# Moved pieces in the attention bodies of a transformer block with a mixture of experts, with counts by a scan

## The chip, the cores and the metric

One core of one Trainium2 chip runs the whole block in one launch. The metric is the device time of one execution in microseconds (us). The kernel is bound by one core alone; nothing is exchanged with other cores.

## The reference

The input x has 8 sequences of 512 tokens with 128 channels. Two blocks follow one another, each of the form x + layernorm(block(layernorm(x))).

```python
xn = rms_norm(x, ln1_w)
q, k, v = xn @ Wq, xn @ Wk, xn @ Wv          # 16 heads of 8
q = q * rsqrt(sum(q*q) + eps); k = k * rsqrt(sum(k*k) + eps)
attn = (q k^T + rel_bias[bucket]) * scale     # causal, keys strictly before the query
y = softmax(attn) @ v @ Wo + x
z = relu(rms_norm(y, ln2_w) @ W1) @ W2        # 128 -> 512 -> 128
attention block returns z + y

probs = softmax(x @ router_w.T)               # 8 experts, the 2 best
h = silu(x @ gate_w[e].T) * (x @ up_w[e].T)   # 352 wide
expert block returns sum over the 2 best of probs * (h @ down_w[e].T)
```

Everything is in float32 (the kernel splits q and k into three bfloat16 parts for the scores).

## The kernel before, in words

Each engine runs a program of its own, and semaphores tie the programs together. The attention stage is a loop over bodies b = 0 to 7, one for each sequence. A body has 20 units n: 4 groups of 4 heads, and in each group 5 units u = n % 5. In unit n TensorE makes score matmuls into one of two PSUM buffers (`scores`), ScalarE takes their exp (`exp_unit`), and VectorE or GpSimd multiplies the result by a table of exponentials of the bias: VectorE takes u = 0, 2 and 4, GpSimd u = 1 and 3; in groups 1 to 3 of the bodies 3, 5 and 7 VectorE takes u = 1 as well (`takes`). u = 2 and 3 are the middle multiplies, two instructions each (lines 445 and 446). TensorE then multiplies by the values: `pv01` at unit 4 of the group, `pv23` and `pv4` at units 1 and 2 of the next group. Scores of unit n need the exp of unit n - 2.

Around this frame lie pieces of other sequences, in order written by hand. For each engine a dictionary (`PE_AT`, `ACT_AT`, `DVE_AT`, `POOL_AT`) names the unit in which the engine issues each piece; the second dictionary of each serves the bodies 8 and 9, in which no scores are left and tiles of the expert stage run. The function `due` reads the numbers of the preparing pieces: a number from 0 to 19 is a unit of the body before the one that the piece prepares, a negative number -k is unit 20 - k of the body before that. The other numbers are units of the body after the sequence's own attention (pieces of b - 1) or two after it (routing of b - 2). In a unit an engine first does its share of the frame and then its pieces, in the order of the loop's lines.

- Preparing: ScalarE normalizes x (`xar`), TensorE transposes it (`xt`) and makes q and k in two halves (`qk0`, `qk1`) and v (`val`); ScalarE copies each out of the PSUM bank M0 and squares q and k into SQ. VectorE sums the squares over each head (`norm_sums`, line 1322), ScalarE makes seeds of the inverse roots (`seed`), VectorE improves them (`norm1`) and applies them (`norm2`). TensorE transposes q and k (`turn0`, `turn1`), ScalarE copies the first bfloat16 part, TensorE takes it off (`peel`), ScalarE copies the next (`part`, `half`, `last`). SP writes the parts to DRAM and reads them back in the layout of the scores, which must be there when the body begins. GpSimd scales half of the values (`far`).
- After the attention: ScalarE copies the outputs out (`out0`, `out1`), TensorE transposes them (`o0`, `o1`), VectorE divides, TensorE multiplies by Wo (`yt`, `wo`), VectorE adds the residual XA, a layernorm of x that ScalarE makes (`xa`, line 1052, four activations), then the two layers (`zt`, `h0` to `h3`, `ffn_a`, `ffn`), with inverse roots by GpSimd (`yroot`, `aroot`, `xroot`), and on VectorE `astat`, `ln`, `xstat`, `xb`. The matmul pieces of this chain share two PSUM banks by turns (`uses`, `bank1`); each waits until the piece two before it was drained.
- Routing, for two sequences at a time, in the odd bodies from 3 on: `rx` and `logits` in every body, then on VectorE the two best experts (`top2`, `top2b`), on TensorE the running counts (`count`: one matmul by a triangle and eight by ones, lines 826 and 829), on ScalarE `rexp`, on VectorE `shares` and `place`, which give every token its row. The table of expert tiles (`tab0` to `tab2`) is made in bodies 5, 7 and 9. GpSimd then scatters the token rows to DRAM, eight pieces `sc0` to `sc7` of two indirect DMAs each (line 1752); numbers over 19 are units of the next body.

From unit 14 of body 6 on, TensorE and ScalarE also transpose and copy the experts' weights (lines 843 and 429). The expert stage has 71 tiles of 128 token rows; the first 40 run within bodies 8 and 9, and tile 40 needs the scatters of the last two sequences. GpSimd scatters each tile's results (`put`). A last stage adds the two results of a token, normalizes and stores.

## Time and profile before

| | us |
|---|---|
| median of 3 runs | 595.92 (592.88 to 596.0) |
| the profiled execution's own time | 595.37 |
| its span, first to last instruction | 593.6 |
| TensorE busy | 529.6 (89% of the span) |
| ScalarE busy | 396.9 (67%) |
| VectorE busy | 376.4 (63%) |
| GpSimd busy | 350.6 (59%) |

The profile was taken of one execution. Times are from the span's start. A line such as L862 is a line of the kernel. A row of a timeline gives an instruction's start, its length, engine, line, operation, tiles and shapes; xN merges N in a row, and a bracket tells how long the engine was idle before it and what ended that. PE is TensorE, PEld its weight loads, DVE VectorE, ACT ScalarE, POOL GpSimd. TensorE's matmuls are pipelined, so the length of one reaches beyond the start of the next; the distance between starts is what one costs. The granted clock was full through the attention stage.

### The profile page before, as it was taken

To read this page: it belongs to the slowest core of one execution; us is meant where nothing else is said; L and a number is where in the kernel's file an instruction comes from. 1 tells how busy PE (TensorE), PEld (TensorE's weight loads), DVE (VectorE), ACT (ScalarE), POOL (GpSimd) and SP (SyncE) were. 2 spreads that over 40 slices of the span, in tenths; PEclk is the share of its full clock that TensorE was granted. 3 is DMA by queue.
4 is the path that set the end of the run, shared out by engine and by line. 5 is a ranking of instruction groups with operands and counts; after the bars stand their busy time and mean duration, and the time that the engine had idled before them with its cause. 6 is when DMAs were issued, how large, how long until landed. Compare 5 with 4: busy or idle time off the path is not lost.

```text
span 593.6 us, 14582 instructions
## 1 busy us (share of the span) xinstructions
PE 529.6 (89%) x4947; PEld 388.9 (66%) x4947; DVE 376.4 (63%) x1087; ACT 396.9 (67%) x884; POOL 350.6 (59%) x453
## 2 busy tenths in 40 slices
PE   6989899999899899999899899999899499999980
PEld 5655456556566456555455566889889499999930
DVE  6824583964975956996947786636765155555247
ACT  3488989888978788868788786654544145555425
POOL 6103636545538885356876358488678875465534
PEclk9999999999999999999999999999989789999985
DMA  7245323213214322222834621212122213321174
GB/s 197 77 134 155 107 94 116 68 45 108 81 37 131 103 74 79 81 89 82 206 99 139 145 57 43 63 52 69 55 62 60 73 40 88 82 65 33 33 283 142
DMA packets 47016, 55.62 MB, mean 94 GB/s; under 512 B 7376, under 2 KB 41056, under 8 KB 44784
## 3 DMA queue, kind: packets, MB, share of 16 engines
q1 hardware_dynamic: 42624, 45.76, 26.7%
q0 software_dynamic: 4320, 8.92, 4.6%
q8 instruction: 42, 0.69, 0.5%
q14 instruction: 30, 0.25, 0.1%
HBM read 36.27 MB, written 18.92 MB: 93 GB/s over the span
## 4 chain that ended last, share of the span: by engine, by line
PE 64%; DVE 15%; ACT 8%; issue 4%; DMA 3%; POOL 3%; another core or an unknown queue 2%; DVEq 1%; SPq 0%; ACTq 0%; POOLq 0%
PE SC L862 14%; PE OA L739 9%; PE OA L872 7%; PE M L777 5%; PE M L813 4%; PE SC L721 3%; ACT arena L1006 3%; PE SC L725 2%; PE M L634 2%; DVE SS L1322 2%; PE SC L731 2%; PE M L653 2%; PE M L843 1%; PE M L853 1%
## 5 line engine op out<-in xcount | busy, mean ns | idle before, releaser
L1006 ACT ACTIVATE arena<-SC 128x1024 f32<-128x1024 f32 x160 | 161.8, 1038 | 14.4 <-PE SC L726 11.8
L862 PE MATMUL SC<-arena 128*128 128x128 f32 (+1 forms) x852 | 109.5, 280 | 0.0
L862 PEld LDWEIGHTS SC<-arena 128*128 128x128 f32 (+1 forms) x852 | 102.2, 188 | 0.4 <-issue 0.3
L1752 POOL DMA_INDIRECT slots<-XBA,IDX x64 | 73.6, 1149 | 37.0 <-DVE IDX L1447 19.6
L739 PE MATMUL OA<-arena 128*32 128x256 f32 (+1 forms) x1536 | 88.9, 349 | 6.6 <-DVE arena L446 2.8
L1495 DVE TENSOR_TENSOR arena<-arena,SC 128x256 f32<-128x256 f32 (+1 forms) x142 | 43.7, 348 | 60.8 <-issue 24.0
L872 PE MATMUL OA<-arena 128*128 (+1 forms) x426 | 61.7, 282 | 12.1 <-issue 8.6
L739 PEld LDWEIGHTS OA<-arena 128*32 128x32 f32 x1536 | 39.2, 109 | 44.1 <-issue 22.9
L445 POOL TENSOR_TENSOR arena<-arena 128x512 f32<-128x512 f32 x32 | 42.7, 1336 | 36.2 <-ACT arena L1006 35.6
L872 PEld LDWEIGHTS OA<-arena 128*128 128x128 f32 (+1 forms) x426 | 54.8, 196 | 14.0 <-issue 14.0
L438 POOL TENSOR_TENSOR arena<-arena 128x512 f32<-128x512 f32 x23 | 31.2, 1356 | 48.8 <-ACT arena L1006 48.8
L1763 POOL DMA_INDIRECT ytok<-YSA,XGA x39 | 38.5, 988 | 33.6 <-ACT YSA L1109 27.3
L1103 ACT ACTIVATE arena<-SC 128x256 f32<-128x256 f32 (+1 forms) x142 | 38.6, 324 | 24.4 <-PE SC L862 20.9
L1355 DVE TENSOR_TENSOR arena<-arena 128x1024 f32<-128x1024 f32 x32 | 40.7, 1272 | 17.5 <-ACT arena L1006 17.5
L1503 DVE COPY arena<-arena 128x704 f32 x71 | 38.1, 537 | 16.7 <-issue 12.1
L438 DVE TENSOR_TENSOR arena<-arena 128x512 f32<-128x512 f32 x41 | 34.0, 832 | 18.9 <-ACT arena L1006 18.2
L1763 POOL DMA_INDIRECT ytok<-arena x32 | 32.6, 1019 | 20.4 <-ACT arena L1109 16.0
L725 PE MATMUL SC<-arena 72*128 72x384 bf16 x128 | 35.2, 329 | 6.8 <-ACT arena L1006 6.8
L721 PE MATMUL SC<-arena 72*128 72x512 bf16 x128 | 38.4, 381 | 2.3 <-ACT arena L1006 1.3
L445 DVE TENSOR_TENSOR arena<-arena 128x512 f32<-128x512 f32 x32 | 26.1, 815 | 18.3 <-ACT arena L1006 18.2
L1109 ACT ACTIVATE YSA<-OA,XGA 128x128 f32<-128x128 f32 x39 | 14.3, 368 | 30.6 <-PE OA L872 19.2
L1109 ACT ACTIVATE arena<-OA,arena 128x128 f32<-128x128 f32 x32 | 11.8, 368 | 31.6 <-PE OA L872 18.5
(254 smaller groups left out, 1088.2 us busy)
## 6 DMA issues: line engine op xcount, KB each, us to landing
arena<-parts SPq DMA_DIRECT2D x90, 192.0 KB
parts<-arena SPq DMA_DIRECT2D x16, 384.0 KB, 3.1
arena<-ytok SPq DMA_DIRECT2D x8, 512.0 KB, 6.5
XGA<-slots SPq DMA_DIRECT2D x39, 65.0 KB
arena<-slots SPq DMA_DIRECT2D x32, 65.0 KB
X<-in_L_attn_x SPq DMA_DIRECT2D x4, 512.0 KB, 5.1
out<-X SPq DMA_DIRECT2D x8, 256.0 KB, 2.5
arena<-parts SPq DMA_DIRECT2D x12, 96.0 KB
```

Of the source, the lines that this page charges most:

```text
L438: return eng.tensor_tensor(v, v, tab, ALU.mult)
L445: return [eng.tensor_tensor(a, a, TAB[:, h0:h0 + 3:2, P:3 * P], ALU.mult), eng.tensor_tensor(z, z, TAB[:, h0:h0 + 3:2, P:2 * P], ALU.mult)]
L721: mm = pe.matmul(s[:, 512 * i:512 * i + 512], KS[0:ROWS, h, 0:P], QS[0:ROWS, h, :], start=True, stop=True)
L725: pe.matmul(s[:, 512 * i:512 * i + 384], KS[0:ROWS, h, P:2 * P], QS[0:ROWS, h, P:4 * P], start=True, stop=True)
L739: mm = pe.matmul(OA[32 * j:32 * j + 32, q0:q0 + n], vals[:, t, 32 * h:32 * h + 32], probs(j), start=first, stop=last, skip_group_check=True)
L862: mm = pe.matmul(SC[0:n, r % 2, 512 * m + P * c:512 * m + P * (c + 1)], WSEL[s % 4][:, I * m + i0:I * m + i0 + n], XGT[r % 2], start=True, ...
L872: mm = pe.matmul(OA[:, 0:P], HTB[r % 2][0:n, P * c:P * (c + 1)], WALL[0:n, bass.ds(off + 2 * I + P * c, P)], start=c == 0, stop=c == NIC - 1)
L1006: act.activation(EB[u], SC[:, n % 2, :], ACT.Exp).then_inc(exp_done, 1)
L1355: dve.tensor_tensor(e, e, TAB[:, heads, P:3 * P], ALU.mult).then_inc(mul_dve, 1)
L1495: ins = dve.tensor_tensor(HTB[r % 2][0:k, c0:c1], SGB[r % 2][0:k, c0:c1], SC[0:k, r % 2, 512 + c0:512 + c1], ALU.mult)
L1752: pool.indirect_dma_start(out=slots_d.ap(), out_offset=bass.IndirectOffsetOnAxis(ap=IDX[b // 2 % 2][:, k, T * r + t:T * r + t + 1], axis=0 ...
L1763: pool.indirect_dma_start(out=ytok_d.ap(), out_offset=bass.IndirectOffsetOnAxis(ap=XG[r][:, D + 1:D + 2].bitcast(I32), axis=0), in_=YS[r], ...
```

## The change

The numbers in the dictionaries are set anew. Beside that, three pieces have a new form. `xa`, the residual's normalized x, is made in unit 14 of the sequence's own body, where it was made in unit 1 of the next. The sums of squares are two pieces, one for each half of q and k, in units 17 and 19 (`sums0`, `sums1`). For the counts, VectorE now makes the running sums over the eight blocks of tokens by one scan of 64 elements with a mask that restarts it for each expert; TensorE then needs one matmul by ones in place of eight. MM is stored with experts outside and blocks inside, so that the matmuls read it with a stride. Two memsets on GpSimd make the mask.

```diff
--- before.py
+++ after.py
@@ -40,13 +40,13 @@
 
 
 
-PE_AT = (dict(val=1, turn0=4, turn1=8, xt=-5, qk0=-4, qk1=-2, rx=3, logits=4, vsum=1, o0=3, o1=3, yt=5, wo=6, zt=7, h0=8, h1=9, h2=10, h3=10, ffn_a=12, ffn=13, count=6, peel00=5, peel01=6, peel10=9, peel11=10),
+PE_AT = (dict(val=2, turn0=4, turn1=8, xt=-5, qk0=-4, qk1=-2, rx=2, logits=4, vsum=0, o0=3, o1=3, yt=5, wo=6, zt=7, h0=8, h1=10, h2=10, h3=11, ffn_a=13, ffn=14, count=8, peel00=5, peel01=6, peel10=9, peel11=12),
     dict(rx=0, logits=1, vsum=0, count=3, o0=1, o1=2, yt=3, wo=5, zt=6, h0=7, h1=7, h2=7, h3=7, ffn_a=8, ffn=8))
-ACT_AT = (dict(val=2, seed=1, xt=-6, qk0=-5, qk1=-2, out0=12, out1=1, rx=2, rexp=6, yt=4, ysq=12, zt=7, h0=8, h1=9, h2=10, h3=10, xb2=3, part0=4, half0=4, last0=6, part1=8, half1=9, last1=10, xar=-7, xa=1),
-    dict(out1=0, rx=0, xb2=2, rexp=3, yt=4, zt=6, ysq=6, h0=6, h1=6, h2=7, h3=7, xa=3))
-DVE_AT = (dict(norm0=-3, norm1=1, norm2=1, lg=2, top2=3, top2b=3, vsum=0, o0=1, o1=1, wo=4, ffn=13, astat=13, place=5, place2=6, tab0=6, tab1=6, tab2=9, ln=16, xstat=16, xb=19),
+ACT_AT = (dict(val=3, seed=0, xt=-5, qk0=-4, qk1=-1, out0=13, out1=1, rx=1, rexp=8, yt=5, ysq=9, zt=7, h0=8, h1=10, h2=10, h3=11, xb2=5, part0=4, half0=5, last0=6, part1=8, half1=9, last1=12, xar=-6, xa=14),
+    dict(out1=0, rx=0, xb2=2, rexp=3, yt=4, zt=6, ysq=6, h0=6, h1=6, h2=7, h3=7))
+DVE_AT = (dict(sums0=-3, sums1=-1, norm1=1, norm2=1, lg=3, top2=4, top2b=5, vsum=0, o0=1, o1=1, wo=4, ffn=14, astat=14, place=6, place2=6, tab0=10, tab1=10, tab2=11, ln=16, xstat=16, xb=19),
     dict(lg=1, top2=1, top2b=2, vsum=0, place=3, place2=3, tab0=4, tab1=17, tab2=21, o0=1, o1=2, wo=5, ffn=8, astat=9, ln=12, xstat=13, xb=15))
-POOL_AT = (dict(far=9, yroot=11, aroot=14, xroot=19, sc0=5, sc1=10, sc2=13, sc3=17, sc4=22, sc5=22, sc6=23, sc7=23),
+POOL_AT = (dict(far=9, yroot=10, aroot=13, xroot=18, sc0=9, sc1=9, sc2=9, sc3=13, sc4=20, sc5=23, sc6=23, sc7=23),
     dict(yroot=6, aroot=9, xroot=13, sc0=3, sc1=4, sc2=4, sc3=5, sc4=5, sc5=6, sc6=7, sc7=8))
 WEIGHTS_AT = (14, 3)
 FIRST = 24
@@ -179,7 +179,9 @@
         REV = sb("REV", [P, R, E])
         MX = sb("MX", [P, 4, R])
         EX = sb("EX", [P, R, E + 1])
-        MM = sb("MM", [P, R, E])
+        MM = sb("MM", [P, E, R])
+        MSUM = sb("MSUM", [P, E, R])
+        MASK = sb("MASK", [P, E, R])
         TB = sb("TB", [P, E])
         POS = sb("POS", [P, R, E])
         PSEL = sb("PSEL", [P, 2, R, E])
@@ -823,12 +825,9 @@
                         mm = pe.matmul(M1[:, E * t:E * (t + 1)], XBT[:, P * t:P * (t + 1)], RT[:, :], start=True, stop=True)
                 else:
                     pe.wait_ge(route_m, b // 2 + 1)
-                    pe.matmul(M1[:, 0:R * E], TRI[:, :], MM[:, :, :].rearrange("p t e -> p (t e)"), start=True, stop=False,
-                              skip_group_check=True)
-                    for t in range(R):
-                        mm = pe.matmul(M1[:, E * (t + 1):E * (R + 1)], ONES[:, :],
-                                       MM[:, t, :].unsqueeze(1).broadcast_to([P, R - t, E]), start=False, stop=t == R - 1,
-                                       skip_group_check=True)
+                    by_tile = lambda a: a[:, :, :].rearrange("p e t -> p t e")
+                    pe.matmul(M1[:, 0:R * E], TRI[:, :], by_tile(MM), start=True, stop=False, skip_group_check=True)
+                    mm = pe.matmul(M1[:, E:E * (R + 1)], ONES[:, :], by_tile(MSUM), start=False, stop=True, skip_group_check=True)
                 mm.then_inc(full1(body, k)[0], 1)
 
             def weights(i):
@@ -1178,9 +1177,8 @@
                     for k, name in enumerate(("xt", "qk0", "qk1")):
                         if 2 <= due(PRE[name], b, n) < NB:
                             pre_copy(due(PRE[name], b, n), k)
-                    if 1 <= b <= NB:
-                        c = b - 1
-                        if n == at["xa"]:
+                    for c in (b - 1, b):
+                        if 0 <= c < NB and NU * b + n == NU * c + PRE["xa"]:
                             xa(c)
                     if b < NB and n == at["out0"]:
                         out_bank(b, 0)
@@ -1316,12 +1314,14 @@
             link(dve.tensor_tensor_scan(CMR[:, 1:P], BR[:, P + 1:2 * P], BR[:, P + 1:2 * P], NEG, ALU.max, ALU.max))
             dve.tensor_scalar(CMR, CMR, -1.0, None, ALU.mult).then_inc(bias_rows, 1)
 
-            def norm_sums(b):
-
-                dve.wait_ge(m0_free, USES0 * b + 3)
-                link(dve.tensor_reduce(SS[:, :].rearrange("p (g h) -> p g h", h=H),
-                                       SQ[:, :, :].rearrange("p t c -> p (t c)").rearrange("p (g d h) -> p g h d", d=DH, h=H), AX, ALU.add))
-                dve.tensor_scalar(SS[:, :], SS[:, :], KQ_EPS, None, ALU.add).then_inc(ss_rdy, 1)
+            def norm_sums(b, i):
+
+                dve.wait_ge(m0_free, USES0 * b + 2 + i)
+                half = slice(2 * T * H // 2 * i, 2 * T * H // 2 * (i + 1))
+                link(dve.tensor_reduce(SS[:, half].rearrange("p (g h) -> p g h", h=H),
+                                       SQ[:, 2 * i:2 * i + 2, :].rearrange("p t c -> p (t c)").rearrange("p (g d h) -> p g h d", d=DH, h=H), AX, ALU.add))
+                if i == 1:
+                    dve.tensor_scalar(SS[:, :], SS[:, :], KQ_EPS, None, ALU.add).then_inc(ss_rdy, 1)
 
             def norm_roots(b):
 
@@ -1416,7 +1416,9 @@
             def second_best(b):
 
                 top(b, 1)
-                dve.tensor_tensor(MM[:, :, :], OH[:, 0], OH[:, 1], ALU.add).then_inc(route_m, 1)
+                link(dve.tensor_tensor(MM[:, :, :].rearrange("p e t -> p t e"), OH[:, 0], OH[:, 1], ALU.add))
+                flat = lambda a: a[:, :, :].rearrange("p e t -> p (e t)")
+                dve.tensor_tensor_scan(flat(MSUM), flat(MASK), flat(MM), 0.0, ALU.mult, ALU.add).then_inc(route_m, 1)
                 dve.tensor_tensor(EX[:, :, 0:E], LG[:, :, :], bc(MX[:, 0, :], [P, R, E]), ALU.subtract)
                 dve.tensor_tensor(EX[:, :, E], MX[:, 1, :], MX[:, 0, :], ALU.subtract).then_inc(route_d, 1)
 
@@ -1512,7 +1514,8 @@
             x_moments(T, HX)
             dve.wait_ge(x_in[1], 16)
             x_moments(HX, 2 * HX)
-            norm_sums(0)
+            norm_sums(0, 0)
+            norm_sums(0, 1)
             norm_roots(0)
             norm_apply(0)
             for i in range(2, 4):
@@ -1532,8 +1535,9 @@
             dve.tensor_copy(TB[:, :], EROW[:, :])
             ones_at_first(0)
             PRE = DVE_AT[0]
-            if PRE["norm0"] < 0:
-                norm_sums(1)
+            for i in range(2):
+                if PRE[f"sums{i}"] < 0:
+                    norm_sums(1, i)
             for b in range(NB + 2):
                 at = DVE_AT[b >= NB]
                 for n in positions(b):
@@ -1551,8 +1555,9 @@
                         select(1)
                     if b == NB and n == 0:
                         step(0, 0)
-                    if 1 <= due(PRE["norm0"], b, n) < NB:
-                        norm_sums(due(PRE["norm0"], b, n))
+                    for i in range(2):
+                        if 1 <= due(PRE[f"sums{i}"], b, n) < NB:
+                            norm_sums(due(PRE[f"sums{i}"], b, n), i)
                     if 1 <= due(PRE["norm1"], b, n) < NB:
                         norm_roots(due(PRE["norm1"], b, n))
                     if 1 <= due(PRE["norm2"], b, n) < NB:
@@ -1690,6 +1695,8 @@
             pool.memset(ONES[:, :], 1.0)
             pool.memset(FEPS[:, :], LN_EPS)
             pool.memset(MH[:, :], -0.5)
+            pool.memset(MASK[:, :, 0:1], 0.0)
+            pool.memset(MASK[:, :, 1:R], 1.0)
             pool.iota(EROW[:, :], pattern=[[REGION, E]], base=0, channel_multiplier=0, allow_small_or_imprecise_dtypes=True)
             pool.iota(REV[:, :, :], pattern=[[0, R], [-1, E]], base=E, channel_multiplier=0, allow_small_or_imprecise_dtypes=True)
             link(pool.iota(SIO[:, :], pattern=[[1, STILES]], base=0, channel_multiplier=0, allow_small_or_imprecise_dtypes=True))
```

## Rows read from the trace of the kernel before

**Rows 1.** The page's chain that ended last, shares of the span by engine.

```profile
PE 64%; DVE 15%; ACT 8%; issue 4%; DMA 3%; POOL 3%; another core or an unknown queue 2%; DVEq 1%; SPq 0%; ACTq 0%; POOLq 0%
```

**Rows 2.** Engines' busy time in six stretches (start:end, length, busy by engine).

```profile
100.00:140.04 40.04, 37.71 (x368) 22.97 (x366) 27.07 (x65) 35.17 (x64) 21.07 (x20) 1.00 0.24 79
140.04:182.27 42.23, 39.85 (x387) 25.00 (x384) 32.60 (x90) 35.33 (x65) 22.12 (x23) 1.00 0.25 81
182.27:224.92 42.65, 38.03 (x369) 23.05 (x367) 28.29 (x66) 35.27 (x64) 35.61 (x33) 1.00 0.30 94
224.92:268.79 43.87, 40.11 (x387) 24.94 (x385) 38.63 (x110) 34.14 (x58) 22.07 (x23) 1.00 0.26 83
268.79:311.83 43.04, 38.15 (x369) 23.00 (x366) 29.41 (x69) 36.30 (x70) 34.61 (x32) 1.00 0.45 127
311.83:357.02 45.19, 42.12 (x414) 27.56 (x412) 35.18 (x102) 35.89 (x80) 23.41 (x25) 1.00 0.42 111
```

**Rows 3.** Timeline of TensorE from unit 18 of body 1 to body 2.

```profile
109.46 0.34 PE L725 MATMUL SC<-arena 72*128 72x384 bf16 x1 [1.09 <-ACT arena L1006]
...
113.19 0.61 PE L721 MATMUL SC<-arena 72*128 72x512 bf16 x2 [0.22 <-ACT arena L1006]
...
119.98 0.65 PE L792 MATMUL M<-IDN,OS 128*128 128x128 f32 x4 [0.95 <-ACT XBT L1093]
...
123.31 0.59 PE L721 MATMUL SC<-arena 72*128 72x512 bf16 x2
...
138.15 2.05 PE L777 MATMUL M<-W,H1T 128*128 128x128 f32 x16
```

**Rows 4.** Timeline of ScalarE, units 13 to 18 of body 2.

```profile
141.60 1.64 ACT L1052 ACTIVATE arena<-X,NM,RSR 128x128 f32<-128x128 f32 x4
...
147.44 0.60 ACT L1018 ACTIVATE arena<-M 128x512 f32<-128x512 f32 x1 [0.89 <-PE M L653]
...
148.41 2.86 ACT L1006 ACTIVATE arena<-SC 128x1024 f32<-128x1024 f32 x3
```

**Rows 5.** Timeline of TensorE in bodies 4, 5 and 7.

```profile
196.90 1.07 PE L739 MATMUL OA<-arena 128*32 128x256 f32 x24 [0.84 <-DVE arena L446]
...
207.21 0.59 PE L721 MATMUL SC<-arena 72*128 72x512 bf16 x2
...
215.93 1.07 PE L739 MATMUL OA<-arena 128*32 128x256 f32 x16 [0.91 <-issue]
...
264.78 1.08 PE L739 MATMUL OA<-arena 128*32 128x256 f32 x24 [1.14 <-DVE arena L446]
...
337.37 0.66 PE L843 MATMUL M<-IDN,XGA 128*128 128x128 f32 x4 [1.23 <-ACT arena L429]
```

**Rows 6.** Counts in TensorE's timeline of body 3; chain of waits before tile 40.

```profile
167.28 0.41 PE L826 MATMUL M<-MM,TRI 128*128 128x64 f32 x2
167.52 1.90 PE L829 MATMUL M<-MM,ONES 128*128 128x64 f32 x16
...
464.37 6.73 another core or an unknown queue
```

**Rows 7.** Timeline of VectorE in the prologue, body 3's end and body 5.

```profile
12.85 0.41 DVE L1316 TENSOR_TENSOR_SCAN Y<-Y 16x127 f32<-16x127 f32 x1
...
196.77 1.89 DVE L1322 TENSOR_REDUCE SS<-arena 128x128 f32<-128x1024 f32 x1
...
259.50 2.35 DVE L445 TENSOR_TENSOR arena<-arena 128x512 f32<-128x512 f32 x1
261.77 2.95 DVE L446 TENSOR_TENSOR arena<-arena 128x256 f32<-128x256 f32 x1
```

**Rows 8.** Timeline of GpSimd in bodies 4 and 8.

```profile
207.38 2.98 POOL L1752 DMA_INDIRECT slots<-XBA,IDX  x1 [0.17 <-issue]
...
214.56 1.27 POOL L438 TENSOR_TENSOR arena<-arena 128x512 f32<-128x512 f32 x1
...
380.86 1.06 POOL L1763 DMA_INDIRECT ytok<-YSA,XGA  x1 [7.96 <-ACT YSA L1109]
```

## The prediction

> **What bounds the kernel now.** I read the page's chain first: TensorE has 64% of the time of the chain that ended last [rows 1]. Then I cut the attention stage into stretches between the starts of the score matmuls of unit 13 of neighbouring bodies and asked for each engine's busy time [rows 2]. The reader is to see that TensorE idles little: 40.04 - 37.71 = 2.33 us in the first, 2.38 in the next, then 4.62, 3.76, 4.89 and 3.07, together 21.1 us. This, and TensorE work that can be left out, is nearly all that a new order of pieces can win. Third, TensorE's timeline says where the idle time lies. In every body it waits 1.09 us for an exp at unit 18 and 0.95 us for XBT at o1 [rows 3]. Bodies 4 and 6 follow a body in which VectorE takes over GpSimd's first multiplies; there it also waits 0.84 us for the middle multiply at unit 1 and 0.91 us at unit 9. Body 5 has 1.14 us at unit 11, body 7 has 1.23 us at unit 6 [rows 5].
>
> The profiled execution took 595.37 us, 1.8 more than its span; the sum is made against that. The median of the runs shown is 595.92, 0.6 above it.
>
> **The end of a body (units 13 to 19).** I follow ScalarE and TensorE unit by unit from zero, TensorE's start of scores 13. An exp takes 0.92 in a row (2.86 for three, less the last one's tail), the four normalizing activations 1.6, the two qk copies 0.97 (147.44 to 148.41) [rows 4], half of ffn 1.89 (138.15 to 140.04, where the next stretch begins) [rows 2, 3]; the other pieces are distances between starts in the same timelines and stand in both orders alike. As a check, the old order worked out so puts exp 16's end, and scores 18, at 9.4; the trace has 109.46 - 100.00 = 9.46.
>
> The new order puts both xar and xa behind exp 14, and a second ffn half ahead of unit 15. Exp 14 starts at 3.0 and ends at 3.9, xar at 5.4, xa at 7.0, exp 15 at 7.9, the xt copy at 8.5. TensorE wants qk0 at 8.1 and gets it at 8.6: a new wait of 0.5. qk0 runs to 9.7, its copies to 10.7, exp 16 to 11.8. TensorE, done with unit 17 at 10.6, waits 1.2 for it. From there the exps run ahead, and scores 1 of the next body start at 15.4. The old order needs 13.2 (100.00 to 113.19), and 1.9 for the ffn half and 0.3 for vsum that now lie ahead of this point: 15.4 too. The end of a body neither gains nor loses; xa, which leaves unit 1, costs here what it gives there.
>
> **The start of a body (to scores 5).** TensorE: pv23 to 17.0, scores 2, pv4 and val to 19.2. VectorE: unit 19's multiply to 16.1, second half of the sums to 17.3, xb to 18.4 or 19.4 as GpSimd lets it. rx to 19.8. ScalarE: exp 0 to 16.6, root seeds (they wait for the sums) to 18.0, exp 1, out1, the rx copy as soon as rx is there, 20.5, exp 2 to 21.6. o1 needs no wait, scores 4 waits 0.3, scores 5 start at 24.4: 9.0 after scores 1. Before it was 123.31 - 113.19 = 10.1, 9.8 without vsum [rows 3]. So -0.7 for each ordinary end and start (stretches ending in bodies 2, 3, 5), -0.4 for body 1, which has no rx: -2.5. Bounds: +0.6 each (what o1 gives, set against xa's whole 1.6) and -2.0 (nearly all of their idle time): +2 and -7.
>
> **Counts.** TensorE leaves out seven of eight small matmul pairs: 1.90 us for the eight, 0.41 for one pair by itself [rows 6], so 1.5 less. That is TensorE's own path in bodies 3, 5 and 7: -4.5. The scan lengthens VectorE's way to it: one of 127 elements took 0.41 us [rows 7], one of 64 lies between nothing and that, nearer to it: 0.3. TensorE meets that only in unit 8, behind h0. In body 9 the same chain (scan, count, place, scatters) sets the wait of 6.73 us before tile 40 [rows 6]; 1.5 less 0.3 gives -1.2 there. Reading MM with a stride costs the two matmuls left nothing at best and their own length again at worst; I take nothing. Counts: -5.7, bounds -6.5 and -3.
>
> **The placing** now waits for rexp behind ScalarE's unit 8, so VectorE stands still in unit 6 and starts unit 7's multiply 34.6 us after scores 13 of the body before, ending at 36.0; TensorE wants it at 36.8. No wait, but thin cover. Body 5's 1.14 us came from this multiply's two parts stretched to 2.35 and 2.95 us [rows 7]; the table's pieces ahead of it now go to units 10 and 11. I take -1.1 there, bounds 0 and -1.1. In body 7 yt's copy stands a unit later, behind the weight copies that TensorE waited for: -1.0 of the 1.23, bounds 0 and -1.2.
>
> **Bodies 4 and 6, start.** VectorE still does unit 16's multiply, ln, residual, moments and then the middle multiply in one row, so a wait of some 0.75 stays at unit 1. The sums, 1.89 us in one reduction [rows 7], are two of 0.95 to 1.1; unit 19's multiply comes earlier, xb no earlier, and rx waits 0.65. Scores 5 come 26.5 after scores 13; before it was 207.21 - 182.27 = 24.94 [rows 2, 5], 26.8 with the ffn half. -0.3 each, -0.6 in all; bounds +2 and -4.
>
> **Scatters** are the part against the change. Before, four of GpSimd's scatter DMAs stood ahead of unit 3's multiply and four behind it; now two stand in unit 0 and six behind. The four behind took 7.2 us (207.38 to 214.56) [rows 8], the first 2.98, the others 1.3 each with their gaps, and made TensorE wait 0.91 at unit 9. Two more make the multiply of unit 6 late by 1.7 us (six at 1.3) to 3.7 (six at the mean of those four, 1.8, less what starts earlier); I take 2.6. Against 0.91 that is +1.7 each in bodies 4 and 6: +3.4, bounds +1.6 and +5.6. In bodies 3, 5 and 7 six scatters (7.9 us at 1.3) stand between far and unit 13's multiply, which ends at 46.9; TensorE wants it at 47.1. +0.3 each, +0.9, bounds 0 and +9 (at 1.8 each). In body 8 GpSimd stood idle 7.96 us for the first ys [rows 8], with four scatters behind; two of them now fall into that idle time, so yroot comes earlier: -0.9, bounds 0 and -2.
>
> **Rest.** The prologue's sums, on its chain, become two reductions: +0.1, bounds 0 and +0.3. Two small memsets on GpSimd lie beside the load of x. Parts 11 and 12 land four units later, with eight units left until their body; without that cover their DMAs out and in would show. The moves of xt, qk and peel are inside the sums above.
>
> Sum: -2.5 - 5.7 - 1.1 - 1.0 - 0.6 + 3.4 + 0.9 - 0.9 + 0.1 = -7.4, and 595.37 - 7.4 = **588.0 us**.
>
> On unit 7's multiply, the trace has VectorE's 128x512 part at 2.35 us in body 5 [rows 7]. The Trainium skill (SBUF — State Buffer, section "Who interferes with whom") says that a VectorE instruction with two SBUF inputs and a GpSimd instruction that reads SBUF keep each other out for a whole instruction. By it far, now beside unit 7's multiply in odd bodies, could hold that multiply past its cover by about 0.3 us, an estimate: three times 0.3, and the sum would be 588.9.
>
> **Rivals.**
> A. The late waits go too. aroot and xroot stand a unit earlier on GpSimd; if ln then lands ahead of unit 16's multiply and the row on VectorE breaks up, bodies 4 and 6 lose the waits at unit 1 and for rx (-1.2 more each), and with all scatters at 1.3 the terms 3.4 and 0.9 fall to 1.6 and 0. -7.4 - 2.4 - 1.8 - 0.9 = -12.5: 582.9. For it: body 2 shows no such wait, with the same pieces but one multiply. Against it: ln is issued behind that multiply, whatever GpSimd does. Chance 0.20.
> B. The odd bodies give the counts back. If unit 7's multiply takes 5.2 us as both parts did in body 5 (259.50 to 264.72), it ends at 34.6 + 5.2 = 39.8, 3.0 past its cover, in three bodies: +9.0, 597.0. For it: its start now hangs on ScalarE's unit 8. Against it: body 3 shows no wait there. Chance 0.16, with what else ends within 0.5%.
> C. Slower: GpSimd becomes the bound. At 1.8 us a scatter, unit 13's multiply in bodies 3, 5 and 7 comes 2.9 late, and the late ln costs 1.0 more at the next unit 1; bodies 4 and 6 lose 1.1 more, and body 8 wins nothing: -7.4 - 0.9 + 11.7 + 2.2 + 0.9 = +6.5, 601.9. It decides from a mean of 1.7 us. For it: GpSimd is busy 35.6 of 42.65 us in the stretch into body 4 [rows 2]. Against it: in the odd bodies' stretches it is busy 22 of 42 to 44. Chance 0.14.
> That a piece does not move is no rival: the loops read each of these numbers.
>
> **How the numbers follow.** Forecast 0.50, A 0.20, B 0.16, C 0.14. A measurement of this kernel tells about 0.5%, 3 us, from no change. Faster: 0.50 + 0.20 = 0.70; same 0.16; slower 0.14. The forecast's own range is 584 to 592. The range 580 to 596.5 takes in A, and half of B on the other side; C and B's rest, some 0.2, are left out.
>
> **What would show it.** Stretches as in [rows 2]: the one into body 2 near 39.3, those into 3 and 5 near 40.3, into 4 and 6 near 44. In TensorE's timeline the wait at o1 gone, the one at scores 18 still 1 us, a new half at qk0. TensorE's wait at unit 9 of bodies 4 and 6 at 2 to 3 us. L446 of unit 7 in odd bodies ending before TensorE's unit 11. The prediction is wrong if the stretches into bodies 4 and 6 shorten (A), if those into 3 and 5 do not (B), or if TensorE waits for GpSimd's multiply at unit 16 of odd bodies (C).

## The result: slower by 3.4%, and the profile after

The changed kernel takes 614.69 us (median of 10 runs, 611.28 to 617.95), the kernel before 593.81 (10 runs, 590.83 to 598.68). The ratio of the two means is 1.0344, with a 95% interval of 1.0307 to 1.0381. In later measurements the kernel before had medians of 596 to 600 us, so kernels are compared below by their ratio to the runs of before beside them. The profiled execution took 610.88 us, with a span of 609.1.

The page of the kernel after: TensorE's granted clock in 40 slices, and the shares of the chain that ended last [rows 1].

```profile
PEclk9999899989989989979979989999999989999996
PE 54%; DVE 25%; issue 6%; ACT 6%; POOL 3%; DMA 3%; another core or an unknown queue 1%; DVEq 1%; SPq 0%; ACTq 0%; POOLq 0%
```

VectorE's share of the chain went from 15% to 25%, and the clock now falls below full speed in seven of the slices 5 to 24, all in the attention stage. The six stretches from scores 13 to scores 13 again, as in [rows 2] (start:end, length, busy by engine, then the granted clock), kernel after:

```profile
98.25:142.56 44.31, 39.73 (x367) 23.56 (x366) 29.02 (x66) 35.14 (x63) 21.05 (x21) 0.96 0.23 72
142.56:188.15 45.59, 40.35 (x371) 24.02 (x370) 36.68 (x92) 35.40 (x64) 19.67 (x21) 0.96 0.23 73
188.15:235.96 47.81, 39.88 (x367) 23.54 (x366) 30.05 (x67) 35.02 (x63) 36.55 (x36) 0.96 0.26 87
235.96:283.20 47.24, 42.00 (x371) 25.18 (x370) 37.51 (x101) 35.40 (x64) 19.84 (x21) 0.93 0.23 71
283.20:331.14 47.94, 41.22 (x368) 24.81 (x366) 33.11 (x81) 35.03 (x63) 36.70 (x36) 0.93 0.42 120
331.14:375.07 43.93, 41.67 (x399) 27.33 (x397) 32.34 (x93) 36.23 (x79) 20.69 (x24) 0.96 0.50 131
```

They sum to 276.8 us; before it was 257.0. Those 19.8 us are more than the span's 15.5: the rest of the kernel got shorter. The five stretches into bodies 2 to 6 are 3.4 to 5.2 us longer each, the one into body 7 is 1.3 shorter. TensorE idles 4.6 us in the first (44.31 - 39.73; before 2.33), and its clock, 1.00 before, is 0.96 and 0.93: part of each stretch ran at the lower of the two levels.

TensorE's timeline of the kernel after, start of body 3 (as [rows 3] for body 2):

```profile
162.70 0.63 PE L821 MATMUL M<-IDN,XBA 128*128 128x128 f32 x4 [0.58 <-DVE XBA L1619]
...
163.76 1.07 PE L794 MATMUL M<-IDN,OS 128*128 128x128 f32 x8
165.07 0.61 PE L733 MATMUL SC<-arena 72*128 72x256 bf16 x4 [0.25 <-ACT arena L1005]
...
168.75 0.63 PE L668 MATMUL M<-IDN,arena 128*128 128x128 f32 x4 [2.07 <-DVE arena L1342]
...
170.36 0.59 PE L723 MATMUL SC<-arena 72*128 72x512 bf16 x2
...
171.58 1.06 PE L723 MATMUL SC<-arena 72*128 72x512 bf16 x2
```

The wait at o1 is gone (eight transposes in one row), as forecast. In its place, one unit on, stands a wait of 2.07 us at turn0 for the apply (L1342). The scores of unit 5 that follow still take 0.59 us, the next ones, 2.8 us after the wait, take 1.06 for the same two matmuls: TensorE is at 1.2 GHz, which is called the half clock below. Bodies 2 to 6 all show the wait (2.06 to 2.08 us) and slow matmuls behind it.

VectorE of the kernel after, end of body 2 and start of body 3; behind it GpSimd and ScalarE at the same time.

```profile
152.67 2.06 DVE L1607 TENSOR_SCALAR A<-A,MVP,RZ 128x128 f32<-128x128 f32 x4 [1.18 <-POOL RZ L1743]
...
158.08 1.00 DVE L1321 TENSOR_REDUCE SS<-arena 128x64 f32<-128x512 f32 x1
...
160.26 1.01 DVE L1321 TENSOR_REDUCE SS<-arena 128x64 f32<-128x512 f32 x1
...
163.38 1.24 DVE L1330 TENSOR_TENSOR NWA<-RSQ 128x128 f32<-128x128 f32 x1
...
165.57 3.03 DVE L1342 TENSOR_TENSOR arena<-arena,RSQ 128x256 f32<-128x256 f32 x4
```

```profile
157.96 1.07 POOL L1743 TENSOR_TENSOR RZ<-RZ,MH 128x4 f32<-128x4 f32 x1
163.20 1.27 POOL L440 TENSOR_TENSOR arena<-arena 128x512 f32<-128x512 f32 x1 [4.18 <-ACT arena L1005]
166.01 1.45 POOL L447 TENSOR_TENSOR arena<-arena 128x512 f32<-128x512 f32 x1 [1.53 <-ACT arena L1005]
167.42 0.90 POOL L448 TENSOR_TENSOR arena<-arena 128x256 f32<-128x256 f32 x1
```

```profile
161.56 0.31 ACT L1034 ACTIVATE RSQ<-SS 128x128 f32<-128x128 f32 x1 [3.46 <-DVE SS L1324]
```

The same two pieces of VectorE and GpSimd's multiply of unit 3 in body 3 of the kernel before:

```profile
158.38 0.29 DVE L1330 TENSOR_TENSOR NWA<-RSQ 128x128 f32<-128x128 f32 x1
159.62 1.43 DVE L1342 TENSOR_TENSOR arena<-arena,RSQ 128x256 f32<-128x256 f32 x4
160.97 1.28 POOL L445 TENSOR_TENSOR arena<-arena 128x512 f32<-128x512 f32 x1 [4.27 <-ACT arena L1006]
```

The roots' first instruction took 0.29 us in every body before. Here it starts 0.18 us after GpSimd's multiply of unit 1 and ends 0.15 after it: 1.24. The apply's four instructions took 1.43 in every body before, and that multiply started as they ended; now beside it they take 3.03. ScalarE stands for 3.46 us at the root seeds, which now come ahead of exp 1.

### The profile page after: what moved, and what is told of

It is laid out like the page before. It is cut to its first block, busy times and chain, and to the rows that moved or that the text cites. A ratio compares the mean times of both kernels' runs of the same rounds, so it can differ in the third digit from the quotient of the medians.

```text
span 609.1 us, 14494 instructions
## 1 busy us (share of the span) xinstructions
PE 534.6 (88%) x4891; PEld 386.8 (63%) x4891; DVE 387.5 (64%) x1099; ACT 396.7 (65%) x884; POOL 349.9 (57%) x455
## 4 chain that ended last, share of the span: by engine, by line
PE 54%; DVE 25%; issue 6%; ACT 6%; POOL 3%; DMA 3%; another core or an unknown queue 1%; DVEq 1%; SPq 0%; ACTq 0%; POOLq 0%
PE SC L861 14%; PE OA L741 7%; PE OA L871 7%; PE M L815 4%; PE M L779 3%; PE SC L723 3%; DVE arena L1342 3%; ACT arena L1005 2%; DVE SS L1321 2%; DVE A L1607 2%; PE M L707 2%; DVE STP L1391 2%; PE M L636 2%; DVE arena L440 2%; PE M L806 2%
## 5 line engine op out<-in xcount | busy, mean ns | idle before, releaser
L741 PE MATMUL OA<-arena 128*32 128x256 f32 (+1 forms) x1536 | 93.4, 364 | 9.9 <-DVE arena L448 3.1
L861 PEld LDWEIGHTS SC<-arena 128*128 128x128 f32 (+1 forms) x852 | 100.6, 186 | 0.9 <-DVE arena L1505 0.6
L447 POOL TENSOR_TENSOR arena<-arena 128x512 f32<-128x512 f32 x32 | 42.0, 1312 | 78.4 <-ACT arena L1005 78.3
L1759 POOL DMA_INDIRECT slots<-XBA,IDX x64 | 68.3, 1068 | 19.5 <-issue 10.8
L741 PEld LDWEIGHTS OA<-arena 128*32 128x32 f32 x1536 | 41.1, 114 | 52.4 <-issue 26.7
L1355 DVE TENSOR_TENSOR arena<-arena 128x1024 f32<-128x1024 f32 x32 | 41.8, 1307 | 35.2 <-ACT arena L1005 35.0
L440 POOL TENSOR_TENSOR arena<-arena 128x512 f32<-128x512 f32 x23 | 29.7, 1293 | 49.2 <-ACT arena L1005 49.1
L723 PE MATMUL SC<-arena 72*128 72x512 bf16 x128 | 41.8, 411 | 0.5 <-DMA arena<-parts 0.5
L440 DVE TENSOR_TENSOR arena<-arena 128x512 f32<-128x512 f32 x41 | 31.4, 767 | 11.3 <-ACT arena L1005 11.0
L447 DVE TENSOR_TENSOR arena<-arena 128x512 f32<-128x512 f32 x32 | 25.3, 791 | 19.9 <-ACT arena L1005 18.7
```

The lines of the kernel that those rows point to most:

```text
L440: return eng.tensor_tensor(v, v, tab, ALU.mult)
L447: return [eng.tensor_tensor(a, a, TAB[:, h0:h0 + 3:2, P:3 * P], ALU.mult), eng.tensor_tensor(z, z, TAB[:, h0:h0 + 3:2, P:2 * P], ALU.mult)]
L723: mm = pe.matmul(s[:, 512 * i:512 * i + 512], KS[0:ROWS, h, 0:P], QS[0:ROWS, h, :], start=True, stop=True)
L741: mm = pe.matmul(OA[32 * j:32 * j + 32, q0:q0 + n], vals[:, t, 32 * h:32 * h + 32], probs(j), start=first, stop=last, skip_group_check=True)
L861: mm = pe.matmul(SC[0:n, r % 2, 512 * m + P * c:512 * m + P * (c + 1)], WSEL[s % 4][:, I * m + i0:I * m + i0 + n], XGT[r % 2], start=True, ...
L1355: dve.tensor_tensor(e, e, TAB[:, heads, P:3 * P], ALU.mult).then_inc(mul_dve, 1)
```

## Experiments

Each group names its edit, what was on record, and what was measured. What was measured is the ratio to before, with its 95% interval. "Hold" stands for one added wait on GpSimd. The table has the stretches of the kernels that carry the argument, from their traces (scores 13 to scores 13, into bodies 2 to 7).

| kernel | 2 | 3 | 4 | 5 | 6 | 7 | ratio to before |
|---|---|---|---|---|---|---|---|
| before | 40.0 | 42.2 | 42.7 | 43.9 | 43.0 | 45.2 | 1 |
| after | 44.3 | 45.6 | 47.8 | 47.2 | 47.9 | 43.9 | 1.034 |
| hold | 41.2 | 42.5 | 50.1 | 42.5 | 49.8 | 42.7 | 1.016 |
| hold, one pair of scatters moved | 41.2 | 42.5 | 44.6 | 42.5 | 44.5 | 42.7 | 0.999, then 0.994 |
| seeds behind exp 1 | 41.9 | 43.4 | 49.4 | 43.1 | 49.2 | 42.7 | 1.025 |

**The apply and GpSimd's multiply.** GpSimd holds unit 3's multiply until the apply is done:

```diff
                         pool.wait_ge(exp_done, NU * b + n + 1)
+                        if n == 3 and b + 1 < NB:
+                            pool.wait_ge(qk_norm, b + 2)
```

> The kernel after, where GpSimd holds its multiply of unit 3 until VectorE has done the apply (qk_norm). Theory of the shared port: the apply took 3.03 us beside that multiply and 1.43 without it; so it takes about 1.45 here, qk_norm comes 1.6 us earlier, and TensorE's wait at turn0 falls from 2.1 to about 0.5 us in bodies 2 to 6; the multiply of unit 3 then ends about 1 us later and costs less than 0.5 at pv23 of unit 6. Time 600 to 607 us. Rival: the apply is long for another reason (its sources, a wait inside it): it stays at 3 us, and the kernel is slower than after by the delay, 615 to 622 us.

Measured: 1.0157 (1.0061 to 1.0253), 1.8% below after. VectorE and TensorE of this kernel, body 3 and body 4:

```profile
162.38 1.43 DVE L1342 TENSOR_TENSOR arena<-arena,RSQ 128x256 f32<-128x256 f32 x4
```

```profile
208.67 0.63 PE L668 MATMUL M<-IDN,arena 128*128 128x128 f32 x4 [0.41 <-DVE arena L1342]
...
221.84 1.94 PE L741 MATMUL OA<-arena 128*32 128x256 f32 x16 [3.75 <-issue]
```

The apply is back at 1.43 and turn0 waits 0.4 to 0.5. The stretches into bodies 2, 3 and 5 get 3.1, 3.1 and 4.8 us shorter and their clock is 1.00. Bodies 4 and 6 show a second loss that had been hidden: 3.75 us at unit 9, where GpSimd's multiply stands behind six scatters.

**The clock.** TensorE is kept busy with matmuls while it would wait at turn0:

```diff
                 take0(b, 4 + m)
+                if m == 0 and b >= 2:
+                    keep_busy(9, M0)
                 pe.wait_ge(qk_norm, b + 1)
```

> The kernel after, with nine matmuls of 128x256 (about 1.9 us by the 0.22 us that each takes in the prologue) put ahead of turn0's wait for qk_norm in bodies 1 to 6, into the bank that turn0 overwrites. Theory: the wait of 2.1 us at turn0 is what lets TensorE's clock fall to half, and the half clock costs more than the wait. Then the wait in the trace shrinks to below 0.5 us, no half clock follows it in the attention stage, and the time falls by 8 to 14 us against after, to 601 to 607 us. Rival: the clock falls for another reason (waits of the end of a body, power): then the half clock stays and the time is 614 us or, where the nine matmuls come on top, up to 618.

Measured: 1.0353 (1.0277 to 1.043). The nine took 3.99 us (125.95 to 129.94 in body 2), not 1.9, since each runs as two of 0.23; turn0 came 2 us later. But the clock stayed at 1.00 in all six stretches, and those into bodies 2 and 3 are as long as in after all the same (44.25 and 45.52). So four were run, from b = 3 on:

> The kernel after with four matmuls of 128x256 ahead of turn0's wait in bodies 2 to 6 (nine took 3.99 us and lengthened the wait by 2 us; four take 1.8, inside the 2.1 us of waiting). Theory: the half clock in the attention stage goes as it did with nine, but now nothing is added: the gain is what the half clock costs, about 2 us in each of five bodies: 603 to 607 us for an after of 615, ratio to before 1.015 to 1.022. Rival: the half clock comes back where other waits (unit 1, zt, xt) are long enough, or it costs less than thought: ratio 1.028 or more.

Measured: 1.0275 (1.016 to 1.039). Two stretches of it, into bodies 2 and 3, and TensorE in body 2:

```profile
97.70:140.46 42.76, 39.92 (x374) 24.39 (x375) 29.66 (x66) 34.94 (x63) 21.07 (x21) 1.00 0.25 75
140.46:184.49 44.03, 40.52 (x378) 24.85 (x379) 36.69 (x92) 35.18 (x64) 19.66 (x21) 1.00 0.24 76
```

```profile
121.75 1.99 PE L642 MATMUL M<-IDN 128*128 128x256 f32 x8
123.80 0.66 PE L670 MATMUL M<-IDN,arena 128*128 128x128 f32 x4
```

The apply still takes 3.04 us and turn0 still comes behind it, but the 2 us of waiting are filled, the clock is full, and each stretch is 1.55 us shorter. This is what the half clock costs there, nearly as much again as the 1.6 us by which the apply is longer. The stretches into bodies 4 and 6 got longer (49.6 and 50.8): TensorE waits 2.90 and 2.06 us at unit 7 for VectorE's residual, which starts just as GpSimd has come through its six scatters and the multiply behind them (221.64 against 221.59 in body 4). The program has no wait between the two; what ties them is not shown.

**Why the apply meets the multiply.** Three single edits of after. ScalarE's seeds back behind exp 1 (`seed=1`):

> The kernel after with the root seeds on ScalarE at unit 1 instead of unit 0, so that exp 1 runs in the 3.5 us in which ScalarE waits for the sums. Theory (b): GpSimd's multiply of unit 1 then runs 3 us earlier, ahead of the roots (0.29 us instead of 1.25), so qk_norm comes about 1 us earlier; exps 2 and 3 come 1 us earlier as well, and GpSimd's multiply of unit 3 with them, so that the apply still meets it: the wait at turn0 1 us instead of 2.1: ratio 1.02 to 1.03. Rival: the sums alone set it: the wait at turn0 stays at 1.5 us or more, ratio 1.03 to 1.04.

Measured: 1.0251 (1.0189 to 1.0312). VectorE in body 3:

```profile
161.92 0.29 DVE L1330 TENSOR_TENSOR NWA<-RSQ 128x128 f32<-128x128 f32 x1
...
163.16 1.43 DVE L1342 TENSOR_TENSOR arena<-arena,RSQ 128x256 f32<-128x256 f32 x4
```

Both are back at their old durations in bodies 2 to 6, though GpSimd is not held; more than I expected. But GpSimd's multiply of unit 1 now meets VectorE's multiply of unit 19 (2.30 us, 1.23 in after), for which TensorE waits 1.67 us at unit 2, and the clock is 0.96. Bodies 4 and 6 keep the six scatters (3.44 us at unit 9). The ffn back at units 12 and 13 on TensorE, its post and statistics at 13:

> The kernel after with ffn (both halves on TensorE, its post and statistics on VectorE) a unit earlier again, where it was before (12, 13 and 13). Theory (a): ln no longer waits 1.18 us for GpSimd and takes 1.1 us instead of 2.06, so the sums end 2 us earlier, ScalarE's wait at the seeds falls from 3.5 to 1.5 us, and qk_norm comes 2 to 3 us earlier: the wait at turn0 falls from 2.1 us to under 0.7 and the half clock behind it goes: 600 to 607 us, ratio to before 1.01 to 1.02. Rival: the late sums come from their own order (first half, multiply, second half): the wait at turn0 stays above 1.5 us, ratio 1.03.

Measured: 1.0502 (1.0472 to 1.0532). Theory (a) fell. The wait of ln went and ln took 1.11 us, but the apply still took 3.03 and turn0 still waited 2.07; a wait of 1.20 for xar came on top. In body 3 the sums ended 17.8 us after scores 13 (18.7 in after). With the seeds ahead of exp 1, exps 1 to 3 follow the sums by fixed steps (exp 1 starts 0.85 us after the sums in both), and so do the roots; so roots and apply meet the multiplies of units 1 and 3 though the sums end earlier. With the seeds at unit 1, exp 1 and its multiply come well before the roots, and in body 3 the multiply of unit 3 starts at 165.26, after the apply's end. And xa back at unit 1 (`NU + 1` in place of `PRE["xa"]`):

> The kernel after with the residual's x (xa) back at unit 1 of the next body, nothing else changed. If xa behind exp 14 piles up ScalarE's end of a body (waits at qk0 0.4 to 1.1 us and at xt 1.5 us in odd bodies), these waits go; at the start of a body exps 2 and 3 come 1.6 us later, the rows of VectorE's roots and apply meet GpSimd's multiplies elsewhere, and the wait at turn0 falls from 2.1 to 1 us or less. Both together 4 to 8 us faster than after, ratio to before 1.02 to 1.028. Rival: xa gives at one end what it takes at the other, as the prediction had it: 1.03 to 1.04.

Measured: 1.032 (1.0237 to 1.0403). It unties the apply too (1.43; the roots' first instruction stays at 1.24; stretches 41.8, 44.3 and 44.6 into 2, 3 and 5), and again bodies 4 and 6 take 50.3 and 49.1. Moving turn0 and its dependents one unit later:

> The kernel after with turn0 and all that hangs on it (its two residues, ScalarE's three parts) one unit later, so that unit 5's scores and more of unit 4's values run before it. Theory: the wait for qk_norm shrinks from 2.1 to about 0.5 us, the clock stays at full speed and the time falls to 597 to 604 us. Rival (the waits at units 1, rx, xt and qk0 cost by themselves): the wait at turn0 goes but 610 us or more stay.

Measured: 1.0351 (1.0274 to 1.0429). The wait moved one instruction on: in body 3 TensorE waits 2.77 us ahead of the logits, for VectorE's post of o1, which stands behind the same long apply (3.03). The cover that I had counted on hung on that row too.

**The scatters.** First I put all eight back in their old units, in after, with the hold, and with xa back:

> The kernel after with the scatters in the units they had before, nothing else. Theory: the scatters cost only in bodies 4 and 6, and there the late apply hides part of them (the wait at turn0 comes first): 1 to 3 us in each body with the half clock: ratio to before 1.023 to 1.031 for an after of 1.034. Rival: the scatters are the larger part of the loss in these bodies: below 1.02.

> The kernel after with two things: GpSimd holds unit 3's multiply until the apply is done, as in the earlier run (1.0157, whose bodies 4 and 6 still had a wait of 3.8 us at unit 9 behind six scatters), and the eight scatters stand in the units they had before. Theory: the 20 us are the apply held up by the shared port (bodies 2 to 6) and the six scatters in a row (bodies 4 and 6), each with the half clock behind it. Then with both gone the stretches are about 41, 42.5, 43, 42.5, 43 and 42.7 us and the kernel is faster than before: 584 to 592 us for a before of 597, ratio 0.98 to 0.992. Rival: the waits only move on (xb, zt, xt), as they did when the first was taken away: 1.0 to 1.01.

> The kernel after with xa back at unit 1 and the scatters in the units they had before. With xa back alone the apply took 1.43 us in every body, but bodies 4 and 6 took 50.3 and 49.1 us behind the six scatters. Theory as above: without them these two take 43 to 44, the others 41.8, 44.3 and 44.6: ratio to before 0.998 to 1.008, so some 12 us faster than with xa back alone. Rival: bodies 4 and 6 have another reason; then 1.02 or more.

Measured: 1.0478 (1.0405 to 1.0551), 1.0266 (1.0188 to 1.0345) and 1.041 (1.0327 to 1.0493), slower than without for the first, and for the other two by less than their intervals can tell. GpSimd and TensorE of the second, body 3, whose stretch takes 47.9 us against 42.5 with the hold alone:

```profile
176.17 1.23 POOL L1759 DMA_INDIRECT slots<-XBA,IDX  x1 [10.48 <-DVE IDX L1449]
```

```profile
180.78 1.93 PE L741 MATMUL OA<-arena 128*32 128x256 f32 x24 [3.26 <-POOL arena L448]
```

Before, this scatter waited too (9.86 us in body 3), with the multiply of unit 8 behind it. But the indices then came 32.9 us after scores 13 (172.93 - 140.04) and come 37.2 after it here (176.17 - 139.02), since the placing has moved; that is past the multiply's cover. So these three do not settle what the six in a row cost. The next moved one pair alone, `sc5=22` for 23, with the hold:

> The kernel after with GpSimd's hold of unit 3's multiply until the apply is done (1.0157 by itself) and one pair of scatters, sc5, at unit 22 instead of 23, so that it fills the 2.7 us in which GpSimd holds, and four stand behind the multiply as before. Theory: in bodies 4 and 6 the wait of 3.75 us at unit 9 falls to about 1 and the half clock behind it goes; these two stretches fall from 50 to 44 to 46 us, the time by 8 to 12 us: ratio to before 0.996 to 1.004. Rival: the wait at unit 9 is not the scatters' number but when they start: stretches stay above 48, ratio 1.012 or more.

Measured: 0.9986 (0.9958 to 1.0014). The same kernel again, for its stretches:

> The kernel after with the hold and sc5 at unit 22, once more. Theory: stretches of 41.2, 42.5, about 44.5, 42.5, about 44.5 and 42.7 us, apply 1.43 us in every body, the wait at turn0 0.5 and at unit 9 of bodies 4 and 6 about 1 us, no half clock in the attention stage; ratio 0.995 to 1.002. Rival: bodies 4 and 6 still hold a wait above 2 us, and what made the time equal to before lies behind the attention stage.

Measured: 596.07 us, 0.9944 (0.9913 to 0.9975). Its stretches into bodies 4 and 5, and TensorE at unit 9 of body 4:

```profile
182.84:227.45 44.61, 38.14 (x366) 22.97 (x366) 29.74 (x67) 35.03 (x63) 37.62 (x36) 1.00 0.29 93
227.45:269.93 42.48, 38.61 (x369) 23.39 (x370) 36.34 (x101) 35.18 (x64) 20.02 (x21) 1.00 0.26 79
```

```profile
220.24 1.07 PE L741 MATMUL OA<-arena 128*32 128x256 f32 x16 [0.94 <-issue]
```

One wait on GpSimd and one pair of scatters a unit earlier take back the whole loss; the two stretches that had 50 us have 44.5, and the wait at unit 9 is 0.94, as it was before [rows 5]. The kernel is as fast as before or up to 0.9% faster: the first interval takes in 1, the second does not. It is called the cured kernel below. The pair moved without the hold was not run by itself. All three edits without the hold (`seed=1`, ffn at 13, `sc5=22`):

> The kernel after with all three: ffn at 12 and 13, the seeds at unit 1, and sc5 at unit 22; no wait is added. Theory: (a), (b) and (c) together take away the late sums, the late roots and the six scatters in a row, so that no wait above 1 us stays at turn0 or at unit 9 and the clock stays full: the attention stage as long as before or shorter, 588 to 597 us, ratio 0.985 to 1.0. Rival: the apply still meets GpSimd's multiply of unit 3 (it takes 2.4 us or more): 1.01 to 1.02.

Measured: 1.0104 (1.0063 to 1.0146). The apply took 1.43 us up to body 5 and 3.27 in body 6; the stretches into 2, 3 and 5 are 41.1, 42.4 and 42.4, but those into 4 and 6 keep 46.8 and 50.4: in body 4 rx waits 2.29 us for xb.

**The parts of the change in the old units.** All units as before, scan and halved sums kept; then each by itself, in before:

> The kernel after with all units of all four engines (and xa) as before; what stays of the change is the scan behind the counts and the sums in two reductions, both at unit 17. If the units are what costs, as I think, this is faster than before: three times 1.5 us of count matmuls saved on TensorE's path (1.90 - 0.41 [rows 6]) and 1.2 in body 9, so 588 to 591 us, and no half clock in the attention stage. If the scan or the strided read of MM costs something (rival), it is at 597 or above; if the halved sums alone delay qk_norm, TensorE shows a wait of 1 us or more at turn0 here too.

> The kernel before with the sums in two reductions alone, both at unit 17 as before. Theory: the second half ends 0.5 us earlier than the whole did, the multiply behind it then runs beside GpSimd's power, xb comes 0.5 to 1 us later, and the apply falls beside GpSimd's multiply of unit 3: TensorE waits 0.7 us for it at turn0 in bodies 1, 2, 3 and 5. About +1 us in each of these four: 597 to 600 us for a before of 594, ratio 1.005 to 1.010. Rival: the loss in the kernel with old units came from the scan: ratio 0.998 to 1.002 here.

> The kernel before with the scan behind the counts alone; sums, units and xa as before. Theory: what made the kernel with old units (scan and halved sums together, ratio 1.005) no faster is the halved sums, which start VectorE's next multiply 0.5 us earlier, beside GpSimd's power (2.09 us instead of 1.01) and so push the apply beside GpSimd's multiply of unit 3. Without the halves the scan then gives what was forecast: three to four times 1.2 us, 589 to 592 us for a before of 594, ratio 0.992 to 0.996. Rival: the scan takes VectorE's time ahead of the counts, and TensorE waits 1 us for it in each odd body, as in that run: ratio 0.998 to 1.003.

Measured: 1.0051 (1.0008 to 1.0094), 1.0128 (1.0054 to 1.0201) and 0.9992 (0.9958 to 1.0025). GpSimd, then VectorE, with the halves alone, end of body 1 and start of body 2:

```profile
114.87 2.09 POOL L1741 TENSOR_TENSOR RZ<-RZ,MH 128x4 f32<-128x4 f32 x1
```

```profile
121.12 2.52 DVE L1344 TENSOR_TENSOR arena<-arena,RSQ 128x256 f32<-128x256 f32 x4
```

The halves end 0.5 us earlier than the whole did. So the multiply behind them starts with GpSimd's power, which took 1.01 us and now takes 2.09; xb comes later, the apply with it, beside unit 3's multiply: 2.52 us, and TensorE waits 0.66 at turn0 in bodies 2, 3 and 5. Work that is done earlier made the kernel slower. The three stretches into bodies 2, 3 and 5 are 1.0, 1.4 and 1.4 us longer for it; the rest of the 1.3% is not traced. With the scan alone no apply is touched, but TensorE of body 3 gives back what it saves (0.41, 0.57 and 0.83 us):

```profile
168.96 0.45 PE L829 MATMUL M<-MM,TRI 128*128 128x64 f32 x2 [0.41 <-DVE MSUM L1420]
172.97 1.13 PE L815 MATMUL M<-ZT,W 128*128 128x512 f32 x2 [0.57 <-DVE TB L1441]
180.35 1.08 PE L741 MATMUL OA<-arena 128*32 128x256 f32 x24 [0.83 <-POOL arena L448]
```

The stretches into bodies 3 and 5 are 0.8 and 1.9 us longer with it, the one into body 7 is 1.5 shorter. Then the scan with the routing's new units (count at 8, placing at 6, ScalarE's exp at 8):

> The kernel before with the scan, and of the new units only those of the routing: count at unit 8, VectorE's logits, second choice and placing at 3 to 6, the tables at 10 and 11, ScalarE's exp for them at 8. In the old units the scan saved TensorE 1.5 us at the counts and lost 0.4, 0.6 and 0.8 at three waits behind VectorE's chain. Theory: with the count two units later the first two waits go and the saving stays: 1 to 1.5 us in each of three odd bodies: ratio 0.990 to 0.996. Rival: the exp behind unit 8 stops VectorE in unit 6 and its multiply of unit 7 comes late, as in rival B of the prediction: 1.0 or above.

Measured: 1.009 (1.0057 to 1.0123). Neither reason was right: VectorE stood only 0.32 us for that exp; GpSimd's scatter in unit 5 waited 11.22 us for the indices (9.86 before), and TensorE 2.91 us at unit 11 for the multiply behind it. Last, the scan taken out of the cured kernel:

> The kernel after with the hold and with sc5 at unit 22 (0.9986 to before), and the counts as before: no scan, eight pairs of small matmuls instead of one. If the counts' term of the prediction holds in the new order, where the count stands at unit 8 and VectorE's chain is not late for it, this is 1.5 us slower in each of bodies 3, 5 and 7 and 1.2 in body 9: 4 to 6 us, ratio 1.005 to 1.009. Rival: there too TensorE's saved time goes into waits behind VectorE: ratio 0.996 to 1.002.

Measured: 1.0167 (1.012 to 1.0214), 2.2% above the cured kernel with the scan. 0.6, 0.6 and 1.5 us of it are in the stretches into 3, 5 and 7. Those into 4 and 6 differ by -0.8 and +4.0, the latter with a wait of 2.67 at unit 14 and half clock; 5.1 lie behind scores 13 of body 7. So the scan helps in the new order, but only 2.7 us are shown to be the counts on TensorE's path; I did not settle how the rest hangs on it.

## Why the prediction was wrong, by its steps

**The start of a body is the step that failed.** Scores 5 was put at 24.4 us after scores 13. In the stretch shown it comes at 170.36 - 142.56 = 27.8, though the end of the body went better than forecast: scores 1 at 14.4 instead of 15.4, with 0.38 us at qk0 and no wait at scores 18. From scores 1 to scores 5 it is 13.4 us, where 9.0 were summed. The working named no wait at turn0; 2.07 us stand there. Three things were missed:
- ln was given no wait and no neighbour. The statistics moved to unit 14, so VectorE waits 1.18 us for GpSimd's root, and ln then runs beside unit 16's multiply: 2.06 us. The second half of the sums ended at 18.7, not 17.3.
- Roots and apply were priced as before. They took 0.95 and 1.6 us more, in five bodies.
- The clock was taken as full throughout. The half clock behind the wait cost 1.55 us in each stretch in which it was taken away alone.

Nor is the late apply all of it. With the hold and the moved pair the stretches into bodies 2, 3 and 5 take 41.2, 42.5 and 42.5 us, where 39.3 and near 40.3 were forecast: the gain that was summed for the start of a body is not there without the late apply either.

The row to ask was at hand: what GpSimd does while VectorE does the apply, in the old order and in the new. The Trainium skill (SBUF — State Buffer, "Who interferes with whom") says that a VectorE instruction with two SBUF inputs and a GpSimd instruction that reads SBUF keep each other out for a whole instruction. The trace agrees: 0.29 became 1.24 us beside a multiply of 1.27. The prediction used this rule in one place, for unit 7's multiply, and nothing came there (no wait at unit 11 of bodies 3 and 5); one piece earlier, VectorE's multiply of unit 6 took 1.77 us beside GpSimd's of unit 8, and TensorE waited 0.66 at unit 9. It had to be asked of every piece whose neighbours on GpSimd changed. The same section of the Trainium skill says that a tensor_reduce never contends on trn2; the half's 1.00 us beside GpSimd's power of 1.07, and 1.01 alone, agree.

**Scatters.** The mechanism held in bodies 4 and 6, but behind another wait, and the size came out at its upper bound: 3.75 and 3.17 us at unit 9 with the hold, where 2 to 3 were forecast, and 0.94 and 0.71 when the pair is moved. The lower clock of these stretches (0.90 and 0.93) was not in the term either: with the pair moved it is 1.00 and 0.96, and they are 5.5 and 5.3 us shorter. In after itself turn0's wait came first and hid it, so the forecast sign "2 to 3 us at unit 9" was not to be seen. In the odd bodies unit 13's multiply brought TensorE no wait. But it waits 1.72 and 1.30 us for xar at the end of bodies 3 and 5, where nothing was forecast; whether that hangs on the six scatters there is open (see the rivals).

**Counts.** The operations cost what was said. TensorE of the kernel after, body 3, against [rows 6]:

```profile
179.16 0.45 PE L829 MATMUL M<-MM,TRI 128*128 128x64 f32 x2
179.43 0.41 PE L830 MATMUL M<-MSUM,ONES 128*128 128x64 f32 x2
```

The strided read costs next to nothing (0.27 us between the two starts, 0.24 before), the scan 0.29 us. But 1.5 us off TensorE is 1.5 us only where TensorE is alone on the path: in the old units waits took it back in bodies 3 and 5, in the cured order 0.6 remains there, and body 7 keeps all of it in both.

**The rest.** Body 7 gained 1.3 us (with the counts more was forecast). Behind scores 13 of body 7 the kernel after takes 234.0 us, before 236.6: 2.6 gained for the 2.1 of body 8 and body 9 together. Ahead of scores 13 of body 1 it gains 1.75, where 0.4 was forecast; but with the scan alone, which changes nothing there, the same part is 1.3 longer than before, so it tells little. One reading of the kernel before was too broad: the wait at unit 18 is 1.36 us in body 5, and body 6 has none.

**Rivals.** None was the one. C had the right engine, GpSimd, and the second loss, in bodies 4 and 6, is its queue of scatters; the first is not, but the way its multiplies and VectorE's hold each other up. Its sign in odd bodies, a wait at unit 16, did not come. What stays open: TensorE still waits 1.80 and 1.30 us for xar at the end of bodies 3 and 5 in the cured kernel, whose stretches into bodies 4 and 6 are 2.0 and 1.4 us longer than before. ScalarE's timeline goes one step further back, cured kernel, body 3:

```profile
188.24 1.02 ACT L1005 ACTIVATE arena<-SC 128x1024 f32<-128x1024 f32 x1 [3.12 <-remote]
```

This is exp 14, with xar next. TensorE's matmuls for it ended at 185.72; in body 2 the same exp stood 0.64 us. GpSimd's six scatters in a row ended at 187.31. What keeps exp 14 is not shown.

## What to carry to other kernels

A piece's duration on VectorE can belong to its neighbour on GpSimd (here 3.03 us against 1.43): after moving anything, lay both timelines side by side and reprice each two-input piece that meets another. A wait of 2 us on TensorE can cost nearly twice its length (here 2.07 and 1.55 us), as the clock falls behind it. Look at the granted clock of the stretch for it: the wait of 1.80 us in the cured kernel left it at 1.00. Before a piece goes ahead of an exp, ask which later pieces it ties to that exp, and look for a second wait hidden behind the first.

## What was not expected of the hardware

- TensorE's granted clock, 1.00 in all six stretches before, was 0.93 to 0.96 in those with the wait of 2.07 us; with 1.99 us of matmuls in that wait it was 1.00 in the first two, and with the apply back at 1.43 us and a wait of 0.4 to 0.5 it was 1.00 in bodies 2, 3 and 5.
- GpSimd's power on 128x4 elements took 1.01 us or 2.09 us, by whether VectorE's 128x1024 multiply started with it.
- A 0.5 us earlier end of one reduction made the kernel 1.3% slower (0.5 to 2.0%).
- VectorE's tensor_scalar of four 128x128 took 2.06 us beside a GpSimd multiply and 1.11 without.
